# Flamingo gated cross-attention layer: values of a group's second batch multiplied behind the scores of the next group's first

### Which function is being tuned?

```python
# x: 16 batches x 112 tokens x 512; ctx: 16 x 375 x 512, used as cached keys and as cached values
h = layernorm(x)
q, k_new, v_new = h @ wq.T, h @ wk.T, h @ wv.T
k = concat([ctx, k_new]); v = concat([ctx, v_new])          # 375 + 112 = 487 keys
attn = softmax(q @ k.T / sqrt(512))
x = x + tanh(g_xattn) * ((attn @ v) @ wo.T)
# then: x = x + tanh(g_ffn) * FFN(layernorm(x)), quantized ternary weights, hidden size 1408
```

### What was edited?

TensorE's order from the middle of a super-group on. Before: v product of batch three, values of batch two, scores of batch three, v product of batch four, transposes of batch three's probabilities, scores of batch four. After: v product of three, scores of three, values of two, transposes of three's probabilities, v product of four, scores of four. ScalarE's `o` of batch two moves behind the exp of batch three, and on ScalarE and VectorE the splitting of the transposed probabilities of batch three (`pt`) moves ahead of that of the v product of batch four (`v`). No operation is added or taken away.

```diff
 # ScalarE, even(s)
                 v(g + 1, 0)
-                o(g, 1)
                 if ks:
                     sign_w(ks[-1])
 # ScalarE, odd(s)
                     normalise(g + 2, 0)
                     normalise(g + 2, 1)
                 exp(g, 0)
+                o(g - 1, 1)
+                pt(g, 0)
                 v(g, 1)
-                pt(g, 0)
 # VectorE, odd(s)
                 rowmaxima(g, 0)
                 if ws:
                     magnitudes(ws[0])
+                pt(g, 0)
                 v(g, 1)
-                pt(g, 0)
                 rowmaxima(g, 1)
 # TensorE, even(s)
                 v(g + 1, 0)
-                values(g, 1)
 # TensorE, odd(s)
                 scores(g, 0)
+                values(g - 1, 1)
+                transpose_p(g, 0)
                 v(g, 1)
-                transpose_p(g, 0)
                 scores(g, 1)
```

### Where does the old version spend its time?

One profiled execution on the slowest core, in us unless ns is written; L12 is line 12 of the kernel. 1 busy time (PEld: TensorE's weight loads), 2 busy tenths in 40 slices (PEclk: granted clock), 3 DMA queues, 4 the chain that ended last, 5 costly groups with the idle time before them and its releaser, 6 DMA issues.

```text
span 388.8 us, 5776 instructions
## 1 busy us (share of the span) xinstructions
PE 378.6 (97%) x1916; PEld 278.3 (72%) x1927; DVE 232.3 (60%) x480; ACT 206.5 (53%) x318; POOL 210.7 (54%) x155
## 2 busy tenths in 40 slices
PE   6999999999999999999999999999999999999996
PEld 5898867898878897778887778888664444444454
DVE  5796475344645322543112433678899788989875
ACT  3544454325453367575556454465754765564653
POOL 4448999881699953699845790002232244244121
PEclk9999999999999999999999999999999999999999
DMA  6956796874677851674865486657323344645532
GB/s 208 350 222 208 281 280 214 280 255 151 181 237 264 286 193 42 227 239 125 292 209 212 145 278 214 215 210 259 54 35 76 83 80 105 108 99 109 117 100 81
DMA packets 44412, 71.20 MB, mean 183 GB/s; under 512 B 27364, under 2 KB 27620, under 8 KB 44132
## 3 DMA queue, kind: packets, MB, share of 16 engines
q1 hardware_dynamic: 44132, 70.43, 58.8%
q10 hardware_dynamic: 256, 0.46, 0.3%
HBM read 57.38 MB, written 7.34 MB: 166 GB/s over the span
## 4 chain that ended last, share of the span: by engine, by line
PE 67%; POOL 12%; DVE 8%; DMA 6%; ACT 3%; issue 3%; SPq 0%; DVEq 0%; ACTq 0%; POOLq 0%
PE bank L1225 57%; POOL v_lo L467 5%; PE bank L1465 4%; POOL kT_lo L453 3%; POOL v_hi L465 2%; DVE hid L1095 2%; DMA ffn_raw<-wffn 2%; DMA vraw<-ctx 2%; PE bank L1333 2%; POOL kT_hi L451 1%; DMA wraw<-wqT 1%; DVE wk_lo L897 1%; PE bank L1315 1%; PE bank L1235 1%; ACT hid L754 1%
## 5 line engine op out<-in xcount | busy, mean ns | idle before, releaser
L1225 PE MATMUL bank<-ffn_ternary,xqT 128*128 128x512 bf16 (+1 forms) x330 | 68.6, 361 | 1.1 <-DVE hid L1095 0.8
L1225 PEld LDWEIGHTS bank<-ffn_ternary,xqT 128*128 128x128 bf16 x336 | 32.2, 98 | 37.2 <-issue 4.6
L467 POOL TENSOR_TENSOR v_lo<-vraw,v_hi 125x1536 fp32r<-125x1536 f32 x16 | 56.1, 3507 | 1.3
L496 POOL TENSOR_SCALAR hq<-hid 128x768 bf16<-128x768 f32 (+1 forms) x26 | 19.9, 777 | 59.9 <-ACT hid L760 59.9
L453 POOL TENSOR_TENSOR kT_lo<-kraw,kT_hi 128x1500 fp32r<-128x1500 f32 x16 | 50.2, 3137 | 1.3
L754 ACT ACTIVATE hid<-bank,xdq 128x512 f32<-128x512 f32 (+1 forms) x42 | 25.9, 642 | 31.7 <-PE bank L1225 31.5
L451 POOL TENSOR_SCALAR kT_hi<-kraw 128x1500 fp32r<-128x1500 f32 x16 | 23.1, 1445 | 33.5 <-PE bank L1225 30.1
L465 POOL TENSOR_SCALAR v_hi<-vraw 125x1536 fp32r<-125x1536 f32 x16 | 23.7, 1482 | 18.3 <-PE bank L1225 8.2
L485 POOL TENSOR_SCALAR xc<-xc,xmul 128x512 f32<-128x512 f32 x14 | 9.7, 692 | 42.7 <-DVE xmul L1089 42.7
L1465 PE MATMUL bank<-ffn_ternary,hqT 128*128 128x512 bf16 x138 | 32.2, 379 | 0.3
L1095 DVE SCALAR_TENSOR_TENSOR hid<-bank,xdq,hid 128x512 f32<-128x512 f32 (+1 forms) x42 | 28.6, 699 | 5.1 <-ACT hid L754 5.0
(11 more groups left out here) (162 smaller groups left out, 934.3 us busy)
## 6 DMA issues: line engine op xcount, KB each, us to landing
ffn_raw<-wffn SPq DMA_DIRECT2D x24, 704.0 KB, 5.3
vraw<-ctx SPq DMA_DIRECT2D x16, 768.0 KB, 4.7
kraw<-ctxT SPq DMA_DIRECT2D x16, 750.0 KB, 5.5
ot<-o_dram SPq DMA_DIRECT2D x14, 256.0 KB, 3.1
x<-x SPq DMA_DIRECT2D x7, 512.0 KB, 4.6
out<-yb SPq DMA_DIRECT2D x13, 256.0 KB, 2.2
xb<-x SPq DMA_DIRECT2D x14, 224.0 KB, 4.9
o_dram<-ob SPq DMA_DIRECT2D x14, 224.0 KB, 4.9
```

The lines of the kernel that those rows point to most:

```text
L467: eng.tensor_tensor(vv[LO][0:CK, u, 0:3, :], vraw[0:CK, :, :], fr(vv[HI][0:CK, u, 0:3, :]), ALU.subtract).then_inc(v_split[u], 1)
L496: eng.tensor_scalar(hq[:, u, a], hid[:, u, a], -MAGIC, 1.0, ALU.add, ALU.mult).then_inc(hq_ok[u], 1)
L1225: ins = nc.tensor.matmul(dst, a, b, start=(n == 0), stop=(n == len(pairs) - 1))
```

### How fast was the old version?

| | before |
|---|---|
| median of 3 runs | 391.11 us |
| the profiled execution's own time | 390.8 us |
| its span in the profile | 388.8 us |
| TensorE matmul (PE) busy | 378.6 us, 97% |
| VectorE (DVE) busy | 232.3 us, 60% |
| ScalarE (ACT) busy | 206.5 us, 53% |
| GpSimd (POOL) busy | 210.7 us, 54% |
| granted TensorE clock | 1.0 |

### Did it help?

Slower: a run takes 1.9% more time than it did.

The changed kernel takes 398.64 us (median of four runs, 396.68 to 399.84) against 390.84 us for the kernel before (four runs beside it): ratio 1.019, 95% interval 1.014 to 1.024. That is 7.8 us slower, about twice the 3.6 us that were forecast, and above the range.

What follows compares the result with a forecast made beforehand. The prediction took TensorE to bound the stage, with the third batch's exp now due 2.8 us earlier. It summed 391.1 + 1.9 + 0.4 + 1.3 = 394.7 us, range 392.7 to 396.6.

Steps and rivals of the forecast that it cites:

- the 3.6 us that were forecast: Whole kernel: added time from later fourth scores, 1.9, 0.4 and 1.3 us in the first three super-groups, 0 in the last.
- That ScalarE reaches the exp only behind its normalising passes, however early the scores come: ScalarE, third batch's exp: two normalising passes waiting for VectorE's shift stand before it; chain to exp's end takes 3.6 us.
- The strongest way to the other side: First super-group: shift over a microsecond sooner, exp keeps up everywhere, two TensorE waits go; about 390.2 us.
- The two waits that it would have saved: TensorE, first super-group: 0.49 us for the low probabilities and 0.64 us for GpSimd's keys.
- The waits, forecast as over 3 us, 0.4 us and 1.8 us in the first three super-groups: TensorE before the third batch's transposes: idle until its exp ends; charged +1.9, +0.4 and +1.3 us.
- No cost in the last super-group: Last super-group: it has no normalising passes before the exp, so the change adds 0 us.
- a new wait on TensorE costs its full length: TensorE, the bounding engine: a new wait adds its full length; the v product after it stays at 2.8 us.
- 1.6 us priced in the forecast: Third super-group: 1.8 us wait for the exp, less the 0.2 us TensorE waited for that exp before.
- The 0.3 us that a later wait of TensorE was to give back: Third super-group: a later TensorE wait takes back about 0.3 us of the loss, leaving +1.3 us.

### Why the direction held and the size was missed

The main cause, as measured: the change asks for the third batch's exp 2.8 us earlier on TensorE, while ScalarE still puts two normalising passes in front of it. TensorE stands still until the exp is there, and behind the long waits (2.02 and 1.70 us in the first trace) its granted clock falls to 1.2 GHz for most of the next 12 matmuls. With the normalising passes put behind the exp, and nothing else altered, the kernel takes 391.86 us instead of 398.76 (each the median of runs side by side), level with the kernel before (391.58).

The changed kernel was traced in two runs, of 396.68 and 398.19 us, called the first and the second trace here.

- That ScalarE reaches the exp only behind its normalising passes, however early the scores come: right. The chain from the start of normalising to the end of the exp measured 3.6 us (53.76 to 57.36), as it did before the change.
- The strongest way to the other side was that VectorE's shift, which releases the normalising passes, comes over a microsecond sooner in the first super-group, so that the exp keeps up. The first trace has just that: the shift ended at 53.73 us in place of 55.57. TensorE still waited 2.02 us, so this way was closed even where its condition held. (The two waits that it would have saved are 1.1 us together, which gives 390.0 us and not the 390.2 stated.)
- The waits, forecast as over 3 us, 0.4 us and 1.8 us in the first three super-groups: right in the last two (0.29, 1.70). The first depends mostly on how long VectorE's shift takes: 2.02 us with a shift of 0.16 us, 3.60 us with one of 1.34 us.
- No cost in the last super-group: the exp was in time there, as said. But the first transposes of the projection waited 0.4 us for their data, a term that the sum had not. The load of these rows is issued when the fourth v product ends (233.70 us) and took 3.1 us; the change took the transposes of the third batch's probabilities (0.4 us) out of what TensorE did meanwhile, and left only the fourth scores.
- The step that failed is the one that priced a wait on TensorE at its own length, "a new wait on TensorE costs its full length": the next matmuls were put down at 2.8 us as before. They took 4.4 us. Two traces of the same kernel with the same wait (1.69 and 1.70 us), one with the clock whole and one with it fallen, differ by 1.57 us up to the next transposes. The third super-group shows it best: from the second super-group's transposes of x to the third's the kernel before took 56.48 us, the changed kernel 57.99 us where the clock held (124.80 to 182.79) and 59.50 us where it fell. That is 1.5 and 3.0 us more, against 1.6 us priced in the forecast (before the 0.3 of the last point). With 32 small matmuls put into the two long waits, the mean clock stayed at 0.999 or above and the kernel took 395.50 us: 3.26 us less than the changed kernel, and 3.9 us above the kernel before, against the forecast 3.6. That is the missing term; it nearly doubled the loss. Rows of the kernel before, then of the changed kernel's first trace:

```profile
119.41 0.93 PE L1235 MATMUL bank<-ident,xb 112*128 112x112 f32 x8
...
175.89 0.93 PE L1235 MATMUL bank<-ident,xb 112*128 112x112 f32 x8
```

```profile
121.46 0.93 PE L1235 MATMUL bank<-ident,xb 112*128 112x112 f32 x8
...
180.96 0.93 PE L1235 MATMUL bank<-ident,xb 112*128 112x112 f32 x8
```

- The 0.3 us that a later wait of TensorE was to give back: about right in the first trace. TensorE was 5.07 us behind the kernel before at the third super-group's transposes of x (180.96 against 175.89) and 4.69 us behind at the last super-group's second transposes of probabilities (221.62 against 216.93). The second trace gave nothing back: 6.90 us, then 7.00 us.

In the v products around the waits, matmuls of 512 columns start 0.23 us or 0.43 us apart, apart from the first of a product and the places where the clock changes. In the kernel with the filled waits, 32 matmuls of 128x128 take 1.96 us in the first filled wait, and the 32 of the same form with which TensorE starts the kernel, from rest, take 3.59 us, although the profile records a clock of 1.0 there. The Trainium skill, in "TensorE: Matmul & The Clock Gate", section "What's actually happening", says that the throttle is the default and activity releases it, with only two levels. These rows agree.

How much of one run's time is a fall and how much a longer shift was read from two traces only; the spread of the changed kernel (396.6 to 400.0 us over eight runs) was not split further. The trace with one fall has a mean clock of 0.996, the one with two 0.991; by that measure (an estimate) the eight runs, at 0.987 to 0.996, had one to three falls each, nearly two on average, which at 1.57 us fits the 3.26 us that the filled waits gave. The number of falls does not order the times, though: runs at 0.991 took 396.55 to 400.01 us. Why one wait of 1.69 us was followed by no fall stays open. The first trace also has 0.8 us more than the kernel before at its very end: the span ends 2.9 us behind VectorE's last operation, in place of 2.2 us in the kernel before and in the changed kernel's second trace. So it is not put down to the change.

### What carries over to other kernels?

Before a consumer on the bounding engine is moved ahead, list what its producer's engine does in front of the result, in that engine's own order: an earlier input does not make an earlier output when something else stands before it. Move the producer in the same change: here two passes put behind the exp were worth 6.9 us, and even then the new order only drew level with the old one. And price an idle stretch on TensorE as the wait plus what the next matmuls lose at the lower clock: here 1.6 us behind each of three waits of 1.7 to 3.6 us, and nothing behind a fourth of 1.7 us.

### What did the runs show of the hardware that was not expected?

- After TensorE had stood still for 2.02, 3.60 and 1.70 us, the granted clock went to 0.50 and came back within the next product; after 1.69 us it once stayed at 1.00. The fall came after the wait, behind 2.02 and 1.70 us only at the fourth matmul of the next product, so it is not seen as idle time: the profile counts TensorE as busy there.
- An operation of VectorE on two columns (112x2) took from 0.16 us to 2.64 us. VectorE in the repeated run of the changed kernel:

```profile
83.95 0.16 DVE L856 RECIPROCAL rstd<-std 112x2 f32<-112x2 f32 x1
84.14 2.64 DVE L861 SCALAR_TENSOR_TENSOR shift<-mv,rstd 112x2 f32<-112x2 f32 x1
```

and GpSimd at that time:

```profile
83.29 3.48 POOL L467 TENSOR_TENSOR v_lo<-vraw,v_hi 125x1536 fp32r<-125x1536 f32 x1
```

  Both end at about 86.8 us. In the kernel before, the shift of the third super-group, at 166.62, lasts 1.15 us and ends at 167.77, with GpSimd's operation that had started at 166.32 and lasted 1.45 us. The Trainium skill, in "SBUF — State Buffer", section "SBUF: two separate sides", says that VectorE with two inputs in SBUF and GpSimd take a shared pair of ports by an exclusive lock, for the whole instruction; these rows agree. It matters here because that small operation released the normalising passes, and so the exp. A near tie seems to have decided the first wait: in the first trace the shift of the first super-group is recorded at 53.57 us and GpSimd's operation at 53.56, and the shift took 0.16 us; in the second trace they are recorded at 54.06 and 53.95, and the shift took 1.34 us and ended with GpSimd's.
